# Step 0 of a top-p graph layer: one ScalarE search point instead of two, the second weighed by VectorE

## The chip, the cores and the metric

The kernel runs on one core of one Trainium2 chip. Its time is the device time of one execution in microseconds (us). Five engines work beside each other: TensorE (PE in the profile, its weight loads PEld), VectorE (DVE), ScalarE (ACT), GpSimd (POOL) and SyncE (SP), which issues the transfers. They meet only at semaphores.

## The reference

`x` is 4096 x 256, `adj` is 4096 x 4096. After a layer norm and a relu, two steps (`s` = 0 and 1) each make a new attention matrix and apply it:

```python
def _adj_from_feats(Xa, W1, W2, W3):
    logits = (Xa @ W1) @ W2 @ (Xa @ W3).T
    # softmax of each row; keep the largest entries until their mass reaches P_NUC = 0.9,
    # the entry that crosses 0.9 included; everything else becomes 0; softmax again
    ...
for s in range(2):
    A = _adj_from_feats(Xa, W1, W2, W3)
    Xf = Rf @ Xf                     # Rf, Rb: adj + I with rows or columns scaled
    Xb = Rb @ Xb
    Xa = A @ Xa
    Z = Z + (Xf @ U1[s] + Xb @ U2[s] + Xa @ U3[s])
return x + layer_norm(h + Z) * gamma + beta
```

So for each of the 4096 rows a threshold has to be found exactly: the 0.9 quantile of the row's mass, with no sort.

## The kernel before, in words

Rows are worked in `T` = 32 tiles of 128. A tile's row of 4096 probabilities lies in `probs[:, b]`, with `BUFS` = 3 buffers, so three tiles are under way at once. In the steady part of step 0, while TensorE works on tile t (function `tile` of `attend`, eight stages k = 0 to 7):

- **TensorE** transposes 4 blocks of tile t's kept probabilities per stage (`transposes`, L837), multiplies them with the nodes (`weighted`, L848), and between the two does pieces of the product with adj for tile t + 3 (`adj_piece`, L825). `ADJ_AT` puts pieces 0 and 1 at k = 0, 2 at k = 1, 3 at k = 2, and so on to piece 6 at k = 5 and piece 7 at k = 6. After k = 2 and k = 5 it makes half of the logits of tile t + 3 (`logit_rows`, L811 and L812).
- **ScalarE** copies each transposed batch out of PSUM (`to_sbuf`, L667), at k = 0 also the finished rows of tile t - 1 (`new_rows`, L675), and after the copies of the stages in `PASS_AT` it does one pass over the row of tile t + 2 (`search_pass`): pass 0 and 1 are Exp (L618, L622), 2 and 3 are Relu and Sign at the first search point (L645), 4 and 5, at k = 5 and 6, Relu and Sign at the second point. The accumulated Relu and Sign give the mass above the point and the count.
- **GpSimd** has two jobs in one order (`tile0`). `add_columns` adds up the columns of each piece of adj (L414, L418, L419). `newton` makes the next search point out of a Relu and Sign pair: e = 0 after pass 3 (the new point is written at L435, its negative at L436, which releases ScalarE's pass 4 through `point_set`), e = 1 after pass 5 (L438, which releases VectorE through `search_done`).
- **VectorE** works one tile ahead (`choose(t + 1)`): `find_cut` from the points (L1079 to L1128), `isolate`, which keeps what lies below the cut in one pass over the row (L1189), takes the 8 largest of each of 16 segments and 32 of these in order, then `keep` (L1319), one more pass, and `masked`, for which TensorE's first transposes of tile t + 1 (stage k = 7 of tile t) wait. Between these it takes logits out of PSUM (`evacuate`, L1031) and then the adj rows (`read_adj`, L1040), both for tile t + 3. If a row of the tile isn't settled by 32 candidates, the branch `resolve` does further passes.
- **SyncE** loads adj in pieces of 256 KB into a ring of `RING` = 4 buffers. The load of piece n waits until TensorE has used piece n - 4 and, in step 0, until GpSimd has added it up:

```python
sp.wait_ge(adj_used, n + (1 - RING))
if s == 0:
    sp.wait_ge(cols_added, n + (1 - RING))
```

In what follows the mark of a tile is the start of its `new_rows` copy (L675), which comes right after TensorE's last product for the tile before.

Of the kernel before, what the change touches and what calls it, by code (L numbers as in the profile page):

```python
# [11 lines left out]
ALU = mybir.AluOpType  # L12
# [24 lines left out]
BUFS = 3  # L37
BODY = (T - 5) // BUFS
LEADS = (3, 1)
POINTS = (2, 3)  # L40
AIMS = ((12.0, 14.0), (16.0, 16.0, 16.0, 18.0))
ROUNDS_OF_8 = (4, 6)
NSEG = 16
# [13 lines left out]
FAR = 1e5  # L57
SLACK = 4e-6
PASSES = tuple(2 + 2 * n for n in POINTS)
PASS_AT = ((0, 1, 2, 3, 5, 6), (0, 1, 2, 3, 4, 5, 6, 7))  # L60
V_OUT = 6
INVERT_AT = 1
V_DVE = T // 2
# [29 lines left out]
def build(nc, x, adj_t, W1, W2, W3, U1, U2, U3, gamma, beta, out):  # L93
    ctx = ExitStack()
    with ctx:
# [126 lines left out]
        logits_free = sem("logits_free")  # L222
        negmax_ready = sem("negmax_ready")
        passes_done = sem("passes_done")
        point_set = sem("point_set")
        search_done = sem("search_done")
        masked = sem("masked")
        tr_full = sem("tr_full")
# [163 lines left out]
        def _(pool):  # L392
# [26 lines left out]
                        pool.tensor_tensor(out=mine, in0=mine, in1=low, op=ALU.add).then_inc(cols_added, 1)  # L419
                    seq.renew()  # L420

            def newton(u, b, e):

                goal, mass, move, slope, grow = (step[:, k:k + 1] for k in range(5))
                pool.wait_ge(passes_done, passed(u, 0) + (4 + 2 * e))
                carry_wait()
                seq.mark(pool.tensor_scalar(goal, sums[:, b, 0:1], P_NUC, None, ALU.mult))
                seq(pool.tensor_scalar(mass, signs[:, b, e:e + 1], 0.5, AIMS[0][e] + N / 2, ALU.mult, ALU.add))
                seq(pool.tensor_scalar(mass, mass, points[:, b, e:e + 1], relus[:, b, e:e + 1], ALU.mult, ALU.add))
                seq(pool.tensor_scalar(move, mass, goal, rates[:, b:b + 1], ALU.subtract, ALU.mult))  # L430
                seq(pool.tensor_scalar(move, move, 1.0, -1.0, ALU.min, ALU.max))
                seq(pool.tensor_scalar(slope, move, 0.5, 1.0, ALU.mult, ALU.add))
                seq(pool.tensor_scalar(grow, slope, move, 1.0, ALU.mult, ALU.add))
                if e == 0:
                    seq.mark(pool.tensor_scalar(points[:, b, 1:2], grow, points[:, b, 0:1], BELOW_1, ALU.mult, ALU.min))  # L435
                    pool.tensor_scalar(minus[:, 1:2], grow, minus[:, 0:1], -BELOW_1, ALU.mult, ALU.max).then_inc(point_set, 1)  # L436
                else:
                    pool.tensor_scalar(points[:, b, 2:3], grow, points[:, b, 1:2], BELOW_1, ALU.mult, ALU.min).then_inc(search_done, 1)  # L438
                seq.renew()

            def tile0(t, b, last=False):
                if not last:
                    add_columns(t + LEADS[0], range(5))
                    newton(t + 2, (b + 2) % BUFS, 0)
                    add_columns(t + LEADS[0], range(5, NPIECE))
                    newton(t + 2, (b + 2) % BUFS, 1)
                elif t + 2 < T:
                    newton(t + 2, (b + 2) % BUFS, 0)
                    newton(t + 2, (b + 2) % BUFS, 1)

            pool.wait_ge(q_done, NGROUP)
            add_columns(0, range(NPIECE))
            for u in range(1, LEADS[0]):
                newton(u - 1, u - 1, 0)
                add_columns(u, range(RING))
                newton(u - 1, u - 1, 1)
                add_columns(u, range(RING, NPIECE))
            tile0(0, 0)
            tile0(1, 1)
            for i in range(BODY):  # L460
# [100 lines left out]
        def _(act):  # L561
# [42 lines left out]
            def search_pass(s, t, b, k):  # L604

                log_z, neg_log_z, spread, log_spread, root, lead, point0 = (guess[:, j:j + 1] for j in (0, 2, 3, 4, 5, 6, 7))
                next1, next2, left, gain, half = (guess[:, j:j + 1] for j in (8, 9, 10, 11, 12))
                rate = rates[:, b:b + 1]
                z, z_half = sums[:, b, 0:1], sums[:, b, 1:2]
                e = k // 2 - 1  # L610
                q = guess_seq
                done = passed(t, s) + k
                if k == 0:
                    act.wait_ge(negmax_ready, t + (T * s + 1))
                    q(act.activation(half, negmax[:, b:b + 1], ACT.Copy, scale=0.5))
                    if not isinstance(t, int) or t + s > 0:
                        act.wait_ge(passes_done, done)
                    act.activation(dump[:, :], probs[:, b, :], ACT.Exp, bias=half, scale=-0.5,  # L618
                                   accum_out=z_half).then_inc(passes_done, 1)
                elif k == 1:  # L620
                    act.wait_ge(passes_done, done)
                    act.activation(probs[:, b, :], probs[:, b, :], ACT.Exp, bias=negmax[:, b:b + 1], scale=-1.0,  # L622
                                   accum_out=z).then_inc(passes_done, 1)
                    act.wait_ge(passes_done, done + 1)
                    q(act.activation(guess[:, 0:2], sums[:, b, :], ACT.Ln, scale=1.0 / N))
                    q.mark(act.activation(spread, guess[:, 1:2], ACT.Identity, scale=-2.0, bias=log_z))
                    q(act.activation(neg_log_z, log_z, ACT.Identity, scale=-1.0, bias=fixed[:, 1:2]))
                    q(act.activation(log_spread, spread, ACT.Ln, scale=1.0, bias=fixed[:, 0:1]))
                    q.mark(act.activation(root, log_spread, ACT.Exp, scale=0.5))
                    q(act.activation(rate, log_spread, ACT.Exp, scale=0.5, bias=neg_log_z))  # L630
                    q(act.activation(lead, root, ACT.Identity, scale=-QUANTILE, bias=log_z))
                    if s:
                        q.mark(act.activation(point0, spread, ACT.Identity, scale=2.0, bias=lead))
                    q(act.activation(points[:, b, 0:1], spread, ACT.Exp, scale=2.0, bias=lead))
                    q.mark(act.activation(minus[:, 0:1], points[:, b, 0:1], ACT.Copy, scale=-1.0))
                    if s:
                        q.mark(act.activation(next1, root, ACT.Identity, scale=-2 * P_NUC / DENSITY, bias=point0))
                        q.mark(act.activation(next2, root, ACT.Identity, scale=-4 * P_NUC / DENSITY, bias=point0))
                    q.wait()
                else:  # L640
                    act.wait_ge(passes_done, done)
                    if s == 0 and e and k % 2 == 0:
                        act.wait_ge(point_set, t + 1)
                    func, into = ((ACT.Relu, relus), (ACT.Sign, signs))[k % 2]
                    act.activation(dump[:, :], probs[:, b, :], func, bias=minus[:, e:e + 1],  # L645
                                   accum_out=into[:, b, e:e + 1]).then_inc(passes_done, 1)
                    if s and k % 2 and e < 2:
                        log_next = (next1, next2)[e]
                        point = points[:, b, e + 1:e + 2]
                        act.wait_ge(passes_done, done + 1)  # L650
                        q(act.activation(left, signs[:, b, e:e + 1], ACT.Identity, scale=0.5, bias=fixed[:, 2 + e:3 + e]))
                        q(act.activation(gain, left, ACT.Identity, scale=points[:, b, e:e + 1], bias=relus[:, b, e:e + 1]))
                        if e == 0:
                            q.mark(act.activation(next2, gain, ACT.Identity, scale=rate, bias=next2))
                        q(act.activation(left, gain, ACT.Identity, scale=rate, bias=log_next))
                        q(act.activation(left, left, ACT.Relu, scale=-1.0, bias=fixed[:, 4:5]))
                        q(act.activation(point, left, ACT.Exp, scale=-1.0, bias=fixed[:, 4:5]))
                        q(act.activation(minus[:, e + 1:e + 2], point, ACT.Copy, scale=-1.0))
                q.renew()
# [288 lines left out]
        def _(dve):  # L948
# [74 lines left out]
            for s in range(2):  # L1023
# [114 lines left out]
                def find_cut(b, q):  # L1138

                    signed_sums(b, q)  # L1140
                    upper_end(b, q)
                    if s == 0:
                        place_cut(points[:, b, 2:3], q)
                        return
                    lower_end(b, q)
                    between(q, AIMS[1][2])
                    whole = probs[:, b, :].rearrange("p (k n) -> p k n", k=NSEG)
                    q(v.scalar_tensor_tensor(out=window[:, :, 0:SEG], in0=whole, scalar=new[:, 0:1],  # L1148
                                             in1=whole, op0=ALU.is_ge, op1=ALU.mult, accum_out=new[:, 2:3]))
                    q(v.tensor_tensor(new[:, 1:2], new[:, 2:3], target, ALU.subtract))  # L1150
                    to_ends(q)
                    between(q, AIMS[1][3])
                    place_cut(new[:, 0:1], q)

                def next_point(q, edge=EDGE):
# [133 lines left out]
                def resolve(b, q):  # L1289
# [1 line left out]

                    whole = probs[:, b, :].rearrange("p (k n) -> p k n", k=NSEG)
                    q(v.tensor_tensor(whole, whole, window[:, :, 0:SEG], ALU.max))
                    if s == 0:
                        lower_end(b, q)
                    v.tensor_copy(new[:, 0:1], cut)
                    q(v.tensor_tensor(upper, sums[:, b, 0:1], below, ALU.subtract))
                    q(v.tensor_tensor(new[:, 1:2], upper, target, ALU.subtract))
# [133 lines left out]
```

## Time and profile before

| what | value |
|---|---|
| median of 3 runs | 3281.62 us (3279.96 to 3285.23) |
| profiled execution, time | 3280.33 us |
| its span | 3278.5 us |
| busy: PE, DVE, ACT, POOL | 92%, 79%, 73%, 41% |
| mean granted TensorE clock | 0.97 |
| mean of one logits evacuation (L1031, two per half) | 1221 ns |

Shares of busy time are means over stages that differ. The first 97 us are projections; step 0's tiles run from about 181 to 1454 us, step 1 follows. A timeline row gives start, duration, engine, line, operation, tile written and read, count, and in brackets how long the engine sat idle before it and what ended the wait.

### The profile page before, as it was taken

To read this page: it belongs to the slowest core of one execution; us is meant where nothing else is said; L and a number is where in the kernel's file an instruction comes from. 1 tells how busy PE (TensorE), PEld (TensorE's weight loads), DVE (VectorE), ACT (ScalarE), POOL (GpSimd) and SP (SyncE) were. 2 spreads that over 40 slices of the span, in tenths; PEclk is the share of its full clock that TensorE was granted. 3 is DMA by queue.
4 is the path that set the end of the run, shared out by engine and by line. 5 is a ranking of instruction groups with operands and counts; after the bars stand their busy time and mean duration, and the time that the engine had idled before them with its cause. 6 is when DMAs were issued, how large, how long until landed. Compare 5 with 4: busy or idle time off the path is not lost.

```text
span 3278.5 us, 40934 instructions
## 1 busy us (share of the span) xinstructions
PE 3013.1 (92%) x12064; PEld 2085.0 (64%) x12064; DVE 2577.6 (79%) x7750; ACT 2390.7 (73%) x2934; POOL 1328.4 (41%) x2143
## 2 busy tenths in 40 slices
PE   5859991999999999889999999999999999999997
PEld 2558781887887787754445666666666666666665
DVE  3267779777777777734528999999999999999995
ACT  4547771777777777736747888888888888888881
POOL 0357764577676776501440122222222223223223
PEclk8889995999999999989999999999999999999999
DMA  3211110111111111001011111111111111111110
GB/s 121 76 56 62 63 59 10 56 62 61 61 56 65 56 62 64 27 23 60 22 40 57 49 59 56 49 59 56 49 59 55 52 56 56 52 56 56 52 55 27
DMA packets 126649, 177.92 MB, mean 54 GB/s; under 512 B 13920, under 2 KB 60768, under 8 KB 126304
## 3 DMA queue, kind: packets, MB, share of 16 engines
q1 hardware_dynamic: 126304, 174.31, 16.1%
q8 instruction: 96, 1.57, 0.2%
q14 instruction: 249, 2.04, 0.2%
HBM read 157.48 MB, written 16.78 MB: 53 GB/s over the span
## 4 chain that ended last, share of the span: by engine, by line
DVE 40%; PE 18%; ACT 18%; issue 17%; POOL 6%; SPq 0%; DMA 0%; DVEq 0%; ACTq 0%; POOLq 0%
ACT dump L645 9%; DVE scratch L1229 6%; PE acc L848 5%; DVE scratch L1189 5%; PE sx L825 5%; DVE shared L1194 4%; DVE scratch L1148 4%; ACT probs L622 4%; POOL minus L436 3%; DVE probs L1031 3%; PE sx L899 2%; PE acc L899 2%; DVE shared L1203 2%; DVE shared L1201 2%; PE logits L789 1%
## 5 line engine op out<-in xcount | busy, mean ns | idle before, releaser
L645 ACT ACTIVATE dump<-probs,minus 128x4096 int8<-128x4096 f32 x320 | 1184.9, 3703 | 193.6 <-POOL minus L436 193.1
L848 PE MATMUL acc<-nodes,xt 128*128 128x256 f32 x4096 | 987.8, 384 | 67.2 <-ACT xt L667 63.1
L848 PEld LDWEIGHTS acc<-nodes,xt 128*128 128x128 f32 x4096 | 771.4, 191 | 293.2 <-issue 101.6
L825 PE MATMUL sx<-big,adj_ring 128*128 128x512 f32 x2048 | 917.5, 594 | 8.3 <-DVE parts L1050 7.4
L825 PEld LDWEIGHTS sx<-big,adj_ring 128*128 128x128 f32 x2048 | 372.0, 190 | 400.0 <-issue 387.1
L667 ACT ACTIVATE xt<-tr 128x512 f32<-128x512 f32 x512 | 297.8, 591 | 383.0 <-PE tr L837 359.4
L825 PE MATMUL sx<-nodes,adj_ring 128*128 128x257 f32 x2048 | 487.4, 384 | 14.5 <-DMA adj_ring<-adj_t_dram 12.5
L825 PEld LDWEIGHTS sx<-nodes,adj_ring 128*128 128x128 f32 x2048 | 377.2, 192 | 64.5 <-DMA adj_ring<-adj_t_dram 11.6
L837 PE MATMUL tr<-ident,probs 128*128 128x128 f32 x2048 | 309.8, 274 | 104.3 <-DVE small L1340 104.3
L414 POOL TENSOR_TENSOR parts<-adj_ring 128x256 f32<-128x256 f32 x256 | 310.3, 1212 | 203.9 <-DVE probs L1005 95.5
L1031 DVE TENSOR_SCALAR_CACHE_REDUCE probs<-logits 128x1024 f32<-128x1024 f32 x256 | 305.2, 1221 | 73.1 <-PE logits L812 71.2
L837 PEld LDWEIGHTS tr<-ident,probs 128*128 128x128 f32 x2048 | 256.6, 141 | 163.7 <-DVE small L1340 106.3
L1194 DVE MAX8 shared<-scratch 128x8 f32<-128x256 f32 x960 | 319.1, 412 | 0.0
L1189 DVE SCALAR_TENSOR_TENSOR scratch<-probs,small 128x4096 f32<-128x4096 f32 x64 | 302.8, 4731 | 2.3
L397 POOL TENSOR_TENSOR pads<-ident 128x1 f32<-128x1 f32 x96 | 128.4, 1338 | 380.9 <-ACT dump L645 285.8
L618 ACT ACTIVATE dump<-probs,guess 128x4096 int8<-128x4096 f32 x64 | 237.5, 3710 | 2.1
L622 ACT ACTIVATE probs<-probs,small 128x4096 f32<-128x4096 f32 x64 | 236.8, 3700 | 0.1
L811 PE MATMUL logits<-k_stack,q_tile 128*128 128x512 f32 x512 | 227.2, 444 | 8.2 <-DMA q_tile<-q_dram 7.0
L511 POOL TENSOR_TENSOR small<-bn 128x1 f32<-128x1 f32 x32 | 6.1, 191 | 556.3 <-DVE bn L1056 556.3
L1229 DVE MATCH_REPLACE8 scratch<-shared,scratch 128x264 f32<-128x264 f32 x512 | 206.5, 428 | 0.0
L812 PE MATMUL logits<-k_stack,q_tile 128*128 128x512 f32 x512 | 202.2, 395 | 0.0
L493 POOL TENSOR_TENSOR parts<-big,rinv 128x256 f32<-128x256 f32 x32 | 19.6, 614 | 344.2 <-DMA parts<-base_dram 344.1
(282 smaller groups left out, 3768.4 us busy)
## 6 DMA issues: line engine op xcount, KB each, us to landing
adj_ring<-adj_t_dram SPq DMA_DIRECT2D x512, 256.0 KB, 2.7
q_dram<-probs SPq DMA_DIRECT2D x32, 256.0 KB, 2.5
q_tile<-q_dram SPq DMA_DIRECT2D x64, 128.0 KB, 2.8
nodes<-x_in_dram SPq DMA_DIRECT2D x4, 1024.0 KB, 9.6
base_dram<-parts SPq DMA_DIRECT2D x32, 128.0 KB, 1.7
parts<-base_dram SPq DMA_DIRECT2D x32, 128.0 KB, 2.2
x_in<-x_in_dram SPq DMA_DIRECT2D x32, 128.0 KB, 2.0
out_dram<-x_in SPq DMA_DIRECT2D x32, 128.0 KB, 2.9
```

Source lines behind the costliest of these rows:

```text
L414: seq(pool.tensor_tensor(out=cols_part[:, :, :], in0=piece[:, :, 0:64], in1=piece[:, :, 64:128], op=ALU.add))
L618: act.activation(dump[:, :], probs[:, b, :], ACT.Exp, bias=half, scale=-0.5, accum_out=z_half).then_inc(passes_done, 1)
L622: act.activation(probs[:, b, :], probs[:, b, :], ACT.Exp, bias=negmax[:, b:b + 1], scale=-1.0, accum_out=z).then_inc(passes_done, 1)
L645: act.activation(dump[:, :], probs[:, b, :], func, bias=minus[:, e:e + 1], accum_out=into[:, b, e:e + 1]).then_inc(passes_done, 1)
L667: act.activation(xt[:, k % 2, :], tr[:, k % 2, :], ACT.Copy).then_inc(xt_ready, 1)
L825: ins = nc.tensor.matmul(sx[:, 0:width], adj_ring[:, k % RING, c, :], src[:, ch, 0:width], start=ch == 0, stop=ch == T - 1)
L837: ins = nc.tensor.transpose(tr[:, k % 2, j * P:(j + 1) * P], probs[:, b, (k * TB + j) * P:(k * TB + j + 1) * P], ident[:, :])
L848: ins = nc.tensor.matmul(acc[:, 0:D], xt[:, k % 2, j * P:(j + 1) * P], nodes[:, ch, 0:D], start=ch == 0, stop=ch == T - 1)
L1031: v.tensor_scalar(probs[:, b, k * LW:(k + 1) * LW].rearrange("p (j n) -> p j n", j=2), logits[:, pair, :], -1.0, None, ALU.mult, ALU.min, ...
L1189: q(v.scalar_tensor_tensor(out=window[:, :, 0:SEG], in0=whole, scalar=cut, in1=whole, op0=ALU.is_lt, op1=ALU.mult, accum_out=below))
L1194: v.max(cand[:, 8 * k:8 * k + 8], window[:, k, 0:SEG])
L1229: q.mark(v.match_replace(window[:, k, 0:SEG + PAD], cand_left[:, 8 * k:8 * k + 8], window[:, k, 0:SEG + PAD], 0.0))
```

## The change

In step 0 ScalarE does one Relu and Sign pair instead of two, at k = 2 and 3, and none at k = 5 and 6; `point_set` is gone. GpSimd does one `newton` per tile instead of two. In `tile0` it stood after piece 4 of `add_columns` (and the second after piece 7); now the only one stands after piece 1. VectorE's `find_cut` now, in step 0 too, computes the lower end of the bracket, weighs the row at the new point with a pass of its own (in the changed kernel L1140), moves one end of the bracket there and interpolates. Step 1 is as it was.

```diff
-POINTS = (2, 3)
+POINTS = (1, 3)
...
-PASS_AT = ((0, 1, 2, 3, 5, 6), (0, 1, 2, 3, 4, 5, 6, 7))
+PASS_AT = ((0, 1, 2, 3), (0, 1, 2, 3, 4, 5, 6, 7))
...
-                if e == 0:
-                    seq.mark(pool.tensor_scalar(points[:, b, 1:2], grow, points[:, b, 0:1], BELOW_1, ALU.mult, ALU.min))
-                    pool.tensor_scalar(minus[:, 1:2], grow, minus[:, 0:1], -BELOW_1, ALU.mult, ALU.max).then_inc(point_set, 1)
-                else:
-                    pool.tensor_scalar(points[:, b, 2:3], grow, points[:, b, 1:2], BELOW_1, ALU.mult, ALU.min).then_inc(search_done, 1)
+                pool.tensor_scalar(points[:, b, 1:2], grow, points[:, b, 0:1], BELOW_1, ALU.mult, ALU.min).then_inc(search_done, 1)
...
             def tile0(t, b, last=False):
                 if not last:
-                    add_columns(t + LEADS[0], range(5))
-                    newton(t + 2, (b + 2) % BUFS, 0)
-                    add_columns(t + LEADS[0], range(5, NPIECE))
-                    newton(t + 2, (b + 2) % BUFS, 1)
-                elif t + 2 < T:
-                    newton(t + 2, (b + 2) % BUFS, 0)
-                    newton(t + 2, (b + 2) % BUFS, 1)
+                    add_columns(t + LEADS[0], range(2))
+                if t + 2 < T:
+                    newton(t + 2, (b + 2) % BUFS)
+                if not last:
+                    add_columns(t + LEADS[0], range(2, NPIECE))
...
             for u in range(1, LEADS[0]):
-                newton(u - 1, u - 1, 0)
-                add_columns(u, range(RING))
-                newton(u - 1, u - 1, 1)
-                add_columns(u, range(RING, NPIECE))
+                add_columns(u, range(NPIECE))
+                newton(u - 1, u - 1)
...
                     signed_sums(b, q)
                     upper_end(b, q)
+                    lower_end(b, q)
                     if s == 0:
-                        place_cut(points[:, b, 2:3], q)
-                        return
-                    lower_end(b, q)
-                    between(q, AIMS[1][2])
+                        near = points[:, b, 1:2]
+                        v.tensor_scalar(new[:, 0:1], hi[:, 0:1], 0.9995, near, ALU.mult, ALU.min)
+                        q(v.tensor_scalar(least, lo[:, 0:1], 1.0005, None, ALU.mult))
+                        q(v.tensor_tensor(new[:, 0:1], new[:, 0:1], least, ALU.max))
+                    else:
+                        between(q, AIMS[1][2])
...
                     to_ends(q)
-                    between(q, AIMS[1][3])
+                    between(q, AIMS[s][-1])
                     place_cut(new[:, 0:1], q)
```

On GpSimd, in a steady tile of step 0 before the change, the end of the column sum of piece 4 (its load is the semaphore `adj_loaded0`) stands ahead of the first `newton` (L397 is its first instruction):

```order
L414 TENSOR_TENSOR parts<-adj_ring 128x256 [waits cols_added,adj_loaded0]
L418 TENSOR_TENSOR parts<-parts 128x4x32 [waits pool_seq]
L419 TENSOR_TENSOR parts<-parts 128x128 [waits pool_seq]
L91 ISA [waits pool_seq]
L397 TENSOR_TENSOR pads<-ident 128x1 [waits passes_done]
L427 TENSOR_SCALAR step<-sums 128x1
```

After the change (the lines have moved up by one) piece 1 (`adj_loaded1`) is added up ahead of `newton`:

```order
L413 TENSOR_TENSOR parts<-adj_ring 128x256 [waits cols_added,adj_loaded1]
L417 TENSOR_TENSOR parts<-parts 128x4x32 [waits pool_seq]
L418 TENSOR_TENSOR parts<-parts 128x128 [waits pool_seq]
L91 ISA [waits pool_seq]
L396 TENSOR_TENSOR pads<-ident 128x1 [waits passes_done]
L426 TENSOR_SCALAR step<-sums 128x1
```

and behind `newton`'s last instruction (the new point, released as `search_done`) comes piece 2 (`adj_loaded2`):

```order
L431 TENSOR_SCALAR step<-step 128x1 [waits pool_seq]
L432 TENSOR_SCALAR step<-step 128x1 [waits pool_seq]
L433 TENSOR_SCALAR points<-step,points 128x1 [waits pool_seq]
L91 ISA [waits pool_seq]
L413 TENSOR_TENSOR parts<-adj_ring 128x256 [waits cols_added,adj_loaded2]
```

So pieces 2, 3 and 4 have moved from ahead of the wait for pass 3 to behind it. On ScalarE, before, the two passes of the second point stand between the copies of k = 4 and 5 (x2), k = 6, and k = 7 and the next k = 0 (x2):

```order
L645 ACTIVATE dump,signs<-probs,minus 128x4096 [waits passes_done]
L667 ACTIVATE xt<-tr 128x512 [waits xt_used,tr_full] x2
L645 ACTIVATE dump,relus<-probs,minus 128x4096 [waits point_set,passes_done]
L667 ACTIVATE xt<-tr 128x512 [waits xt_used,tr_full]
L645 ACTIVATE dump,signs<-probs,minus 128x4096 [waits passes_done]
L667 ACTIVATE xt<-tr 128x512 [waits xt_used,tr_full] x2
L675 ACTIVATE big<-acc,small 128x256 [waits xt_used]
```

After it, five copies stand together and nothing is between them:

```order
L634 ACTIVATE dump,relus<-probs,minus 128x4096 [waits passes_done]
L656 ACTIVATE xt<-tr 128x512 [waits xt_used,tr_full]
L634 ACTIVATE dump,signs<-probs,minus 128x4096 [waits passes_done]
L656 ACTIVATE xt<-tr 128x512 [waits xt_used,tr_full] x5
L664 ACTIVATE big<-acc,small 128x256 [waits xt_used]
```

The first four passes have kept their places.

## Rows read from the trace of the kernel before

**Rows 1.** The page: the span.
```profile
span 3278.5 us, 40934 instructions
```

**Rows 2.** Timeline, ScalarE: marks of tiles, and one released pass.
```profile
470.58 0.47 ACT L675 ACTIVATE big<-acc,small 128x256 f32<-128x256 f32 x1 [1.60 <-PE acc L848]
580.36 0.47 ACT L675 ACTIVATE big<-acc,small 128x256 f32<-128x256 f32 x1 [2.82 <-PE acc L848]
...
805.46 0.47 ACT L675 ACTIVATE big<-acc,small 128x256 f32<-128x256 f32 x1 [1.60 <-PE acc L848]
...
832.80 3.71 ACT L645 ACTIVATE dump<-probs,minus 128x4096 int8<-128x4096 f32 x1 [6.69 <-POOL minus L436]
...
843.35 0.47 ACT L675 ACTIVATE big<-acc,small 128x256 f32<-128x256 f32 x1 [1.60 <-PE acc L848]
...
878.74 0.47 ACT L675 ACTIVATE big<-acc,small 128x256 f32<-128x256 f32 x1 [1.14 <-PE acc L848]
...
1371.76 0.47 ACT L675 ACTIVATE big<-acc,small 128x256 f32<-128x256 f32 x1 [1.60 <-PE acc L848]
```

**Rows 3.** Timeline, VectorE, two steady tiles: search begins, keep passes.
```profile
806.00 0.15 DVE L1079 TENSOR_SCALAR small<-sums 128x1 f32<-128x1 f32 x1 [6.49 <-POOL points L438]
...
828.16 4.48 DVE L1319 SCALAR_TENSOR_TENSOR probs<-probs,small 128x4096 f32<-128x4096 f32 x1
...
866.19 4.48 DVE L1319 SCALAR_TENSOR_TENSOR probs<-probs,small 128x4096 f32<-128x4096 f32 x1
```

**Rows 4.** Timeline, GpSimd, the same two tiles.
```profile
825.19 0.19 POOL L397 TENSOR_TENSOR pads<-ident 128x1 f32<-128x1 f32 x1 [5.39 <-ACT dump L645]
...
828.17 4.54 POOL L436 TENSOR_SCALAR minus<-step,minus 128x1 f32<-128x1 f32 x1
...
840.86 0.19 POOL L397 TENSOR_TENSOR pads<-ident 128x1 f32<-128x1 f32 x1 [2.48 <-ACT dump L645]
...
843.83 0.73 POOL L414 TENSOR_TENSOR parts<-adj_ring 128x256 f32<-128x256 f32 x1
...
845.18 0.46 POOL L419 TENSOR_TENSOR parts<-parts 128x128 f32<-128x128 f32 x1
...
866.06 0.29 POOL L436 TENSOR_SCALAR minus<-step,minus 128x1 f32<-128x1 f32 x1
```

**Rows 5.** Timeline, TensorE, tile marked 805.46: piece 6 and the last stage.
```profile
829.22 1.91 PE L825 MATMUL sx<-nodes,adj_ring 128*128 128x257 f32 x8
...
841.32 2.00 PE L848 MATMUL acc<-nodes,xt 128*128 128x256 f32 x8 [1.74 <-ACT xt L667]
```

**Rows 6.** Timeline, VectorE in step 1: lower end, weighing pass, cut.
```profile
2420.34 0.15 DVE L1102 TENSOR_SCALAR ends<-sums 128x1 f32<-128x1 f32 x1
...
2422.38 4.49 DVE L1148 SCALAR_TENSOR_TENSOR scratch<-probs,bracket 128x4096 f32<-128x4096 f32 x1
...
2429.22 0.21 DVE L1124 TENSOR_SCALAR bracket<-bracket 128x1 f32<-128x1 f32 x1
```

**Rows 7.** Timeline, GpSimd and TensorE, ahead of the first tile.
```profile
169.06 0.46 POOL L419 TENSOR_TENSOR parts<-parts 128x128 f32<-128x128 f32 x1
...
172.41 8.62 PE L825 MATMUL sx<-nodes,adj_ring 128*128 128x257 f32 x32 [9.22 <-DMA adj_ring<-adj_t_dram]
```

**Rows 8.** Timeline, TensorE after gaps.
```profile
134.22 8.90 PE L825 MATMUL sx<-nodes,adj_ring 128*128 128x257 f32 x32 [1.98 <-DVE rinv L1042]
...
1402.50 3.78 PE L848 MATMUL acc<-nodes,xt 128*128 128x256 f32 x8 [5.96 <-ACT xt L667]
...
1432.16 1.11 PE L837 MATMUL tr<-ident,probs 128*128 128x128 f32 x4 [7.48 <-DVE small L1340]
```

**Rows 9.** A window: length, TensorE busy (count), granted clock, DMA share, GB/s.
```profile
134.50:137.50 3.00, 3.00 (x8) 0.50 0.00 0
```

**Rows 10.** Timeline, VectorE, ahead of the first tile.
```profile
181.06 0.42 DVE L1040 TENSOR_TENSOR big<-sx,nodes 128x256 f32<-128x256 f32 x1 [29.03 <-PE sx L825]
...
205.49 0.16 DVE L1340 RECIPROCAL small<-small 128x1 f32<-128x1 f32 x1
```

More of the change, by code:

```diff
@@ L224, in build @@
         passes_done = sem("passes_done")
-        point_set = sem("point_set")
         search_done = sem("search_done")
@@ L420, in add_columns, with newton @@
                     seq.renew()
-            def newton(u, b, e):
+            def newton(u, b):
                 goal, mass, move, slope, grow = (step[:, k:k + 1] for k in range(5))
-                pool.wait_ge(passes_done, passed(u, 0) + (4 + 2 * e))
+                pool.wait_ge(passes_done, passed(u, 0) + PASSES[0])
                 carry_wait()
                 seq.mark(pool.tensor_scalar(goal, sums[:, b, 0:1], P_NUC, None, ALU.mult))
-                seq(pool.tensor_scalar(mass, signs[:, b, e:e + 1], 0.5, AIMS[0][e] + N / 2, ALU.mult, ALU.add))
-                seq(pool.tensor_scalar(mass, mass, points[:, b, e:e + 1], relus[:, b, e:e + 1], ALU.mult, ALU.add))
+                seq(pool.tensor_scalar(mass, signs[:, b, 0:1], 0.5, AIMS[0][0] + N / 2, ALU.mult, ALU.add))
+                seq(pool.tensor_scalar(mass, mass, points[:, b, 0:1], relus[:, b, 0:1], ALU.mult, ALU.add))
                 seq(pool.tensor_scalar(move, mass, goal, rates[:, b:b + 1], ALU.subtract, ALU.mult))
@@ L641, in search_pass @@
                     act.wait_ge(passes_done, done)
-                    if s == 0 and e and k % 2 == 0:
-                        act.wait_ge(point_set, t + 1)
                     func, into = ((ACT.Relu, relus), (ACT.Sign, signs))[k % 2]
@@ L1293, in resolve @@
                     q(v.tensor_tensor(whole, whole, window[:, :, 0:SEG], ALU.max))
-                    if s == 0:
-                        lower_end(b, q)
                     v.tensor_copy(new[:, 0:1], cut)
```

## The prediction

> **What bounds the kernel now.** The page gives the span [rows 1] and says that TensorE is busy 92% of it, which is not the bound of step 0. I read step 0 tile by tile instead, by the marks on ScalarE's timeline. Steady tiles repeat at 37.9 us (805.46 to 843.35), but one takes 35.39 (843.35 to 878.74) [rows 2]. The reader should ask what differs between these two. In the slow one GpSimd's last `newton` instruction, L436, starts at 828.17, 0.01 us after VectorE's pass over a whole row (L1319, 828.16), and lasts 4.54 us, as long as that pass; in the other it starts at 866.06, 0.13 us ahead of the pass (866.19), and lasts 0.29 [rows 3, 4]. L436 releases ScalarE's pass 4, which in the slow tile has cost ScalarE 6.69 us of idling [rows 2]; its copies for TensorE stand behind that pass, so TensorE waits 1.74 us in the last stage [rows 5]. So a steady tile now costs 37.9 = TensorE's own 35.4 + about 2.5 lost to a GpSimd instruction shut out by a VectorE pass. VectorE isn't the bound: it idles 6.49 us a tile until GpSimd's second point [rows 3]. One tile holds the `resolve` branch: 470.58 to 580.36, 109.8 us [rows 2]. From `masked` of tile 0 (205.49 + 0.16 = 205.65) [rows 10] to the mark of tile 29 (1371.76) [rows 2] it is 1166.1 us for 29 tiles (0 to 28), the last that carry adj work.
>
> **What is removed.** Two ScalarE passes of 3.71 us [rows 2] a tile, one `newton`, and the wait for the point. None of it is worth its busy time; what it is worth is the 2.5 us above, down to 35.4. That is the most that step 0's tiles can gain: 29 x 2.5 = 73 us.
>
> **What is added on VectorE.** Step 1 shows the same lines. From L1102 to the weighing pass 2.04 us, from the pass to L1124 6.84 [rows 6]. In step 0 three instructions stand where step 1 interpolates with eight, so I take 1.2 instead of 2.04 (bounds 0.8 and 2.04). Sum 1.2 + 6.84 = 8.1 us a tile (7.6 to 8.9). VectorE's tile is now at most 37.9 - 6.49 = 31.4; with 8.1 it is at most 39.5. Built up from pieces it is less: search start to keep 22.16, keep 4.5 [rows 3], evacuation of the second half 2.5, `read_adj` 0.5, sum 29.7, with 8.1 some 37.8. So VectorE alone would put the tile between 37.8 and 39.5, and takes all of the 2.5 us back.
>
> **What the move of `newton` does.** This term decides. GpSimd now stops after piece 1 and waits for ScalarE's pass 3. Those first four passes haven't moved, so the wait ends where it ends today: 825.19 - 805.46 = 19.73 us after the mark [rows 2, 4]. Then `newton`, 840.86 to 843.83 = 2.97; then piece 2, 843.83 to 845.18 + 0.46 = 1.81 [rows 4]; so piece 2 is added up at mark + 24.51. Queued behind that in SyncE's order is the load of piece 6 (ring of 4), and behind it TensorE's stage 5. From the end of such an addition to the first product with the piece loaded behind it: 172.41 - (169.06 + 0.46) = 2.89 [rows 7]. Piece 6 can be used at mark + 27.40. TensorE wants it at 829.22 - 805.46 = 23.76 [rows 2, 5] (nothing before that is stalled, and nothing before that changes). It waits 3.64 us in every tile. Before the change this wait isn't there, since pieces 2 to 4 were added up ahead of `newton`, and the wait for pass 3 only held back pieces that TensorE wants a tile later.
>
> From the start of piece 6 to the next mark an unstalled tile needs 35.39 - 23.76 = 11.63, which gives 27.40 + 11.63 = 39.0. That is above VectorE's 37.8, so VectorE's new work is hidden behind the ring, and the ring is the bound. No circle helps: the mark starts ScalarE's passes, passes, `newton`, piece 2, load, piece 6, stages 5 to 7 and the next mark are one chain. Piece 7 needs piece 3 added: 24.51 + 1.95 + 2.89 = 29.4, wanted later, at 33.1, so it adds nothing unless VectorE's keep pass shuts piece 3 out.
>
> **The clock.** TensorE's granted clock fell to 0.50, which is 1.2 of 2.4 GHz, when it went on after 1.98 us without work [rows 8, 9], and the 32 matmuls took 8.90 us where four pieces at full clock would take 4 x 1.74 = 7.0: 1.9 lost. After 5.96 us the 8 matmuls of a stage took 3.78 [rows 8], against 2.00 after 1.74 us, where it hadn't fallen [rows 5]: 1.8 lost. My gap of 3.64 lies between two that fell, so I add 1.8 a tile (0 to 2.4). The tile: 39.0 + 1.8 = 40.85 us.
>
> **Start and end.** Ahead of tile 0 VectorE waits 29.03 us for the adj rows of tile 2 and begins at 181.06 [rows 10]; GpSimd's waits for ScalarE held that ring up. With both tiles' columns added in one go the products follow TensorE: 134.22 + 8.90 + 7.0 for tile 1, 0.7 between them and 13.9 for tile 2, so 165: 16 us earlier (0 to 16). `choose(0)` grows by 8.1. Net -7.9. In tile 0 ScalarE's first pass starts 1.2 us later than a mark would have it: +1.2. The `resolve` tile keeps its extra: it comes from one row of tile 8 with more than 32 candidates under its cut. Working the search through on the reference's inputs I get that one row with the old rule and with the new one, since its upper end is the same point; cost 109.8 - 37.9 = 72, less some 2 for the slack that `masked` gains: +70. Behind tile 28 nothing of the ring is left: two choices of 24.2 + 8.1 us, begun 3.5 ahead of the mark, end 61 us behind it, where now it is 1432.1 - 1371.76 = 60.3 [rows 2, 8], or 58 if they run as smoothly as without GpSimd beside them: -1.
>
> **Sum.** 29 x 40.85 = 1184.7; + 1.2 + 70 = 1255.9; less 1166.1 gives +89.8; -7.9 and -1: +80.9 us. The profiled execution took 3280.33 us (1.3 under the median of the runs), so 3361; against the median **3362 us**, 2.4% slower.
>
> **A rule on GpSimd and VectorE.** The row first: 4.54 against 0.29 us for the same instruction, by whether it starts 0.01 behind or 0.13 ahead of the pass [rows 3, 4]. The Trainium skill, SBUF — State Buffer, section "SBUF: two separate sides", says that the two share a port pair that is an exclusive lock: whichever starts first has it for its whole instruction, and the other blocks fully. By that rule this change carries one more such pass a tile, three instead of two, and any of them can fall on the new chain; the rows agree with the rule.
>
> **Rivals.**
> 1. *The clock doesn't fall*, since TensorE is busy otherwise; after 1.74 us it hadn't fallen [rows 5]. Tile 39.0: -1.8 x 29 = -52, so 3310. Still slower. Against it: it fell after 1.98 [rows 8].
> 2. *Faster: VectorE is the bound, and piece 6 isn't late.* This needs mark + 24.51 to come 3.6 us sooner, which only an earlier pass 3 could give; it decides once the ring's 39.0 falls under VectorE's 37.8. At 37.8: 29 x 37.8 + 71 = 1167, so +1 - 8.9 = -8, and at an uncontended 36.5 -46: 3235 to 3274, say 3262. For it: the whole 6.69 us wait goes away.
> 3. *Slower still: a pass shuts piece 2 out.* VectorE's choice begins 3.5 us ahead of the mark (adj done at 36.7 of 40.85, 0.5 to read it), and its keep pass starts 22.16 + 8.1 = 30.3 later or, without GpSimd beside it, 28.6: at mark + 25.1 to 26.8. Piece 2's last addition starts at mark + 24.05. If the pass came 1.1 us earlier than my lowest, it would cost 4.5 a tile, from there on in every tile, since both hang on the mark: +131, 3492.
> 4. *The search does another number of `resolve` branches:* 70 us each, 3292 with none, 3432 with two.
>
> **Numbers.** My forecast 0.64, its own range 3345 to 3378 (clock 1.8 to 2.4, start 0 to 16). Rival 1 0.10, rival 2 0.13, rival 3 0.08, rival 4 0.05. The range runs from 3262 to 3385, which leaves out the faster half of rival 2, rival 3 and part of 4. Less than 0.2% (6.6 us) is not told from no change here. Faster 0.13 (rival 2 and a rare sum with rival 4), the same 0.04, slower 0.83.
>
> **What would show it.** On TensorE's timeline, an idle time of 3.6 us ahead of piece 6 in each tile of step 0, put down to the transfer of `adj_ring`, with that piece at clock 0.50 behind it; marks 40.9 apart; no ScalarE wait for GpSimd; VectorE waiting for TensorE's logits or adj instead of for GpSimd; the first choice at about 165 instead of 181; one `resolve`. I am wrong if that gap isn't there, if it is there with the clock at 1.00 (rival 1), if marks are under 37.9 apart (rival 2), or if an addition of piece 2 lasts some 5 us (rival 3).

## The result

The changed kernel takes 3346.65 us (3345.38 to 3348.3, 4 runs) against 3281.55 before (4 runs): ratio 1.0197, interval [1.0179, 1.0215], 2.0% slower. The forecast was 3362 us, 2.4% slower.

### The profile page after: what moved, and what is told of

Same layout as the page of the kernel before. It is cut to its first block, busy times and chain, and to the rows that moved or that the text cites. A ratio compares the mean times of both kernels' runs of the same rounds, so it can differ in the third digit from the quotient of the medians.

```text
span 3346.1 us, 41216 instructions
## 1 busy us (share of the span) xinstructions
PE 3040.3 (91%) x12064; PEld 2110.4 (63%) x12064; DVE 2816.1 (84%) x8544; ACT 2159.5 (65%) x2806; POOL 1224.9 (37%) x1823
## 4 chain that ended last, share of the span: by engine, by line
DVE 42%; PE 25%; ACT 14%; issue 12%; POOL 4%; DMA 3%; SPq 0%; DVEq 0%; ACTq 0%; POOLq 0%
PE sx L814 8%; ACT dump L634 7%; PE acc L837 7%; DVE scratch L1221 6%; DVE scratch L1181 5%; DVE shared L1186 5%; DVE scratch L1140 4%; DVE probs L1020 3%; ACT probs L613 3%; DMA adj_ring<-adj_t_dram 2%; PE sx L888 2%; PE acc L888 2%; DVE shared L1195 2%; DVE shared L1193 2%; PE tr L826 1%
## 5 line engine op out<-in xcount | busy, mean ns | idle before, releaser
L634 ACT ACTIVATE dump<-probs,minus 128x4096 int8<-128x4096 f32 x256 | 947.7, 3702 | 0.5 <-ACT minus L626 0.3
L837 PEld LDWEIGHTS acc<-nodes,xt 128*128 128x128 f32 x4096 | 784.3, 194 | 229.7 <-issue 101.4
L814 PE MATMUL sx<-nodes,adj_ring 128*128 128x257 f32 x2048 | 513.9, 399 | 98.0 <-DMA adj_ring<-adj_t_dram 95.4
L814 PEld LDWEIGHTS sx<-nodes,adj_ring 128*128 128x128 f32 x2048 | 390.5, 199 | 158.0 <-DMA adj_ring<-adj_t_dram 102.3
L413 POOL TENSOR_TENSOR parts<-adj_ring 128x256 f32<-128x256 f32 x256 | 275.5, 1076 | 152.1 <-DVE probs L994 94.8
L1140 DVE SCALAR_TENSOR_TENSOR scratch<-probs,bracket 128x4096 f32<-128x4096 f32 x64 | 294.8, 4607 | 2.3
L800 PE MATMUL logits<-k_stack,q_tile 128*128 128x512 f32 x512 | 227.3, 444 | 8.3 <-DMA q_tile<-q_dram 7.1
L418 POOL TENSOR_TENSOR parts<-parts 128x128 f32<-128x128 f32 x248 | 222.9, 899 | 19.4
```

Source lines behind the costliest of these rows:

```text
L413: seq(pool.tensor_tensor(out=cols_part[:, :, :], in0=piece[:, :, 0:64], in1=piece[:, :, 64:128], op=ALU.add))
L814: ins = nc.tensor.matmul(sx[:, 0:width], adj_ring[:, k % RING, c, :], src[:, ch, 0:width], start=ch == 0, stop=ch == T - 1)
L837: ins = nc.tensor.matmul(acc[:, 0:D], xt[:, k % 2, j * P:(j + 1) * P], nodes[:, ch, 0:D], start=ch == 0, stop=ch == T - 1)
```

## The profile after, read against the one before

The page: the span, the busy times, and the two groups in which the change is seen.

```profile
span 3346.1 us, 41216 instructions
...
PE 3040.3 (91%) x12064; PEld 2110.4 (63%) x12064; DVE 2816.1 (84%) x8544; ACT 2159.5 (65%) x2806; POOL 1224.9 (37%) x1823
...
L634 ACT ACTIVATE dump<-probs,minus 128x4096 int8<-128x4096 f32 x256 | 947.7, 3702 | 0.5 <-ACT minus L626 0.3
...
L814 PE MATMUL sx<-nodes,adj_ring 128*128 128x257 f32 x2048 | 513.9, 399 | 98.0 <-DMA adj_ring<-adj_t_dram 95.4
```

The same two groups in the page of the kernel before:

```profile
L645 ACT ACTIVATE dump<-probs,minus 128x4096 int8<-128x4096 f32 x320 | 1184.9, 3703 | 193.6 <-POOL minus L436 193.1
...
L825 PE MATMUL sx<-nodes,adj_ring 128*128 128x257 f32 x2048 | 487.4, 384 | 14.5 <-DMA adj_ring<-adj_t_dram 12.5
```

The span is 67.6 us longer than in [rows 1]. ScalarE did 64 passes fewer and no longer waits for GpSimd (0.5 us of idling in all, from 193.6). In its place TensorE has 95.4 us of idling ahead of the products with adj, put down to their transfer; the same group had 12.5 before. The waits of the steady stretch, 300 to 1400 us, name the same pair (total, times, longest; 26 waits for the 26 tiles of the stretch that do piece 6):

```profile
PE sx L814 <- DMA adj_ring<-adj_t_dram: 86.9, 26, 4.0
```

A reader who stops here would blame the transfer. GpSimd's timeline shows who kept the load from being issued. This is the tile marked 955.40; L413, L417 and L418 are the three instructions of one addition, and the rows are `newton`'s first, piece 2's three and the first of piece 4:

```profile
975.12 0.20 POOL L396 TENSOR_TENSOR pads<-ident 128x1 f32<-128x1 f32 x1 [14.14 <-ACT dump L634]
...
978.09 0.73 POOL L413 TENSOR_TENSOR parts<-adj_ring 128x256 f32<-128x256 f32 x1
978.90 0.46 POOL L417 TENSOR_TENSOR parts<-parts 128x128 f32<-128x128 f32 x1
979.43 0.45 POOL L418 TENSOR_TENSOR parts<-parts 128x128 f32<-128x128 f32 x1
...
981.95 4.79 POOL L413 TENSOR_TENSOR parts<-adj_ring 128x256 f32<-128x256 f32 x1
```

GpSimd, which had nothing to do for 14.14 us but wait for ScalarE's pass 3, starts `newton` at mark + 19.72 (before: 19.73, [rows 4]) and has piece 2 added up at 979.43 + 0.45 = mark + 24.48. TensorE's timeline, piece 6 in three tiles that follow each other:

```profile
903.11 2.01 PE L814 MATMUL sx<-nodes,adj_ring 128*128 128x257 f32 x8 [3.24 <-DMA adj_ring<-adj_t_dram]
...
942.02 3.37 PE L814 MATMUL sx<-nodes,adj_ring 128*128 128x257 f32 x8 [3.28 <-DMA adj_ring<-adj_t_dram]
...
982.48 2.88 PE L814 MATMUL sx<-nodes,adj_ring 128*128 128x257 f32 x8 [3.15 <-DMA adj_ring<-adj_t_dram]
```

In the last of them piece 6 starts at mark + 27.08, 2.60 us behind the end of piece 2's addition. That is the shortest of the steady tiles: their median is 27.25, and 2.76 behind the addition. The windows of these pieces (length, busy, granted clock, DMA share, GB/s) show what the gap does to the clock:

```profile
903.20:904.90 1.70, 1.70 (x8) 1.00 0.72 212
942.10:945.30 3.20, 3.20 (x9) 0.56 0.39 125
982.50:985.30 2.80, 2.80 (x9) 0.67 0.43 142
```

And ScalarE's marks, which answer to [rows 2]:

```profile
480.74 0.47 ACT L664 ACTIVATE big<-acc,small 128x256 f32<-128x256 f32 x1 [1.14 <-PE acc L837]
591.64 0.47 ACT L664 ACTIVATE big<-acc,small 128x256 f32<-128x256 f32 x1 [2.28 <-PE acc L837]
...
875.94 0.47 ACT L664 ACTIVATE big<-acc,small 128x256 f32<-128x256 f32 x1 [1.14 <-PE acc L837]
914.80 0.47 ACT L664 ACTIVATE big<-acc,small 128x256 f32<-128x256 f32 x1 [1.14 <-PE acc L837]
955.40 0.47 ACT L664 ACTIVATE big<-acc,small 128x256 f32<-128x256 f32 x1 [1.14 <-PE acc L837]
995.86 0.47 ACT L664 ACTIVATE big<-acc,small 128x256 f32<-128x256 f32 x1 [1.14 <-PE acc L837]
...
1439.54 0.47 ACT L664 ACTIVATE big<-acc,small 128x256 f32<-128x256 f32 x1 [1.14 <-PE acc L837]
```

Most steady tiles take 40.5 to 40.8 us. Four of them take 38.9, among them 875.94 to 914.80, the tile whose piece 6 ran at clock 1.00 after the same gap. The `resolve` tile takes 110.9. VectorE's timeline: it starts at 164.17 instead of 181.06 [rows 10], and in the steady tiles it waits for TensorE's logits, not for GpSimd:

```profile
164.17 0.42 DVE L1029 TENSOR_TENSOR big<-sx,nodes 128x256 f32<-128x256 f32 x1 [14.27 <-PE sx L814]
...
196.39 0.17 DVE L1330 RECIPROCAL small<-small 128x1 f32<-128x1 f32 x1
...
981.68 4.47 DVE L1309 SCALAR_TENSOR_TENSOR probs<-probs,small 128x4096 f32<-128x4096 f32 x1
...
988.96 1.23 DVE L1020 TENSOR_SCALAR_CACHE_REDUCE probs<-logits 128x1024 f32<-128x1024 f32 x1 [2.44 <-PE logits L801]
```

Its keep pass (981.68) falls on piece 4, whose first instruction lasts 4.79 us (981.95 above), and nothing waits for that. It starts at mark + 26.28, 1.8 us after piece 2's addition has ended.

## The experiments

Theory (ring): the cost is GpSimd's piece 2, queued behind `newton`, and through the ring TensorE's piece 6. Rivals: VectorE's added pass is the cost; or the place of `newton` costs by way of the search. What the kernel before loses is, by the theory, the shut-out of L436. Times are medians, and ratios are to the kernel before, run on the same chip. The experiments ran on three chips, on which the kernel before took 3281.2 to 3283.7 us, so a difference between two experiments can be off by some 2 us.

**1. `newton` back behind piece 4.**

```diff
-                    add_columns(t + LEADS[0], range(2))
+                    add_columns(t + LEADS[0], range(5))
...
-                    add_columns(t + LEADS[0], range(2, NPIECE))
+                    add_columns(t + LEADS[0], range(5, NPIECE))
```

> The changed kernel with GpSimd's newton behind piece 4 again instead of behind piece 1; all else as changed. Ring theory: the load of piece 6 no longer stands behind newton, the 3.2 us gap ahead of piece 6 and the clock loss behind it go, and the tile falls from 40.65 us to VectorE's own 37 to 38.5; 29 tiles give 3346 - 29 x 2.2 to 3.6 = 3240 to 3285, likeliest 3265. Rival (VectorE's added pass is the cost, the ring only shows the wait): the tile stays at 40 or more, 3335 to 3350.

3279.36 us, ratio 0.9986 [0.9976, 0.9996]. The whole loss goes with this one place in GpSimd's order. Tiles now vary between 35.7 and 40.3 us, 38.0 in the mean, and TensorE waits no more for adj; it waits for VectorE's keep, whose last instruction (L1330) is `masked`:

```profile
647.42 0.66 PE L826 MATMUL tr<-ident,probs 128*128 128x128 f32 x4 [3.14 <-DVE small L1330]
...
685.40 0.66 PE L826 MATMUL tr<-ident,probs 128*128 128x128 f32 x4 [1.11 <-DVE small L1330]
```

So this is the kernel the change would be without its misplaced `newton`: the 2.5 us a tile that ScalarE's wait had cost are won and spent again on VectorE; experiment 4 tests the last part.

**2. Only piece 2 moved back.**

```diff
-                    add_columns(t + LEADS[0], range(2))
+                    add_columns(t + LEADS[0], range(3))
...
-                    add_columns(t + LEADS[0], range(2, NPIECE))
+                    add_columns(t + LEADS[0], range(3, NPIECE))
```

> The changed kernel with only piece 2 moved back ahead of GpSimd's newton (pieces 0, 1 and 2 ahead of it). Ring theory: piece 2 is the one whose place counts; piece 7, loaded behind piece 3, is wanted 5.8 us after piece 6 and is there by then, so this is as good as moving all three back: marks 37.9 apart in the mean, 3270 to 3290. Rival (it takes the whole of GpSimd's slack, so each piece counts): 3300 to 3320.

3265.48 us, ratio 0.995 [0.9933, 0.9966], 4.5 us under the range foretold and better than moving three pieces. Up to 837 us tiles of 35.4 and about 40 take turns; from there on they repeat at 37.3:

```profile
948.78 0.47 ACT L664 ACTIVATE big<-acc,small 128x256 f32<-128x256 f32 x1 [1.14 <-PE acc L837]
986.09 0.47 ACT L664 ACTIVATE big<-acc,small 128x256 f32<-128x256 f32 x1 [1.14 <-PE acc L837]
1023.39 0.47 ACT L664 ACTIVATE big<-acc,small 128x256 f32<-128x256 f32 x1 [1.14 <-PE acc L837]
```

One piece of eight, moved across one wait, is worth 81 us. Why this one settles at 37.3 where the first varies about 38.0 I have not settled.

**3. VectorE's added work taken out, GpSimd's order as changed.**

```diff
+                    if s == 0:
+                        place_cut(points[:, b, 1:2], q)
+                        return
...
-                        q(v.tensor_scalar(flag[:, 0:1], tie_count, 1.5, ratio, ALU.is_ge, ALU.add))
+                        q(v.tensor_scalar(flag[:, 0:1], tie_count, 1e9, 0.0, ALU.is_ge, ALU.mult))
```

This kernel leaves part of the search out: the cut is put at the first new point, and the second line of the edit keeps the `resolve` branch from being taken, so the 70 us of that tile are gone too.

> The changed kernel without VectorE's weighing pass, lower end and interpolation in step 0 (the cut is put at the first Newton point) and with step 0's resolve branch never taken: it leaves out that part of the search. GpSimd's order as changed. Ring theory: marks of steady tiles stay 40.6 us apart (38.9 where the clock doesn't fall), since VectorE isn't on the chain; the total falls only by the resolve branch (70) and by 8 at the first choice and some 10 at the end, to 3255 to 3270. Rival (VectorE's 8 us a tile are the cost): marks fall to 37.9 or below, total 3170 to 3190.

3396.34 us, ratio 1.0343 [1.0323, 1.0364]: with less work, slower by 50 us than the changed kernel, and neither expectation held. Tiles take 44.4 to 46.3 us, 4.7 more in the mean than the steady tiles of the changed kernel. Here are GpSimd's and TensorE's rows of the tile marked 1004.61, and VectorE's:

```profile
1027.28 0.73 POOL L413 TENSOR_TENSOR parts<-adj_ring 128x256 f32<-128x256 f32 x1
1028.09 4.51 POOL L417 TENSOR_TENSOR parts<-parts 128x128 f32<-128x128 f32 x1
```

```profile
1036.13 3.59 PE L814 MATMUL sx<-nodes,adj_ring 128*128 128x257 f32 x8 [7.59 <-DMA adj_ring<-adj_t_dram]
```

```profile
1027.24 5.04 DVE L1312 SCALAR_TENSOR_TENSOR probs<-probs,small 128x4096 f32<-128x4096 f32 x1
```

Relieved of its pass, VectorE begins its keep pass at mark + 22.6 instead of + 26.3, and that is on top of piece 2's addition, whose second instruction lasts 4.51 us instead of 0.46. The gap ahead of piece 6 is 7.59 us. That is the prediction's third rival, met from the other side. Together with experiments 1 and 5 it rules the first rival theory out: VectorE's added work wasn't on the chain, and its place mattered more than its length. The Trainium skill, SBUF — State Buffer, section "SBUF: two separate sides", says that VectorE and GpSimd share a pair of ports as an exclusive lock, and that of a VectorE instruction with two SBUF inputs and a GpSimd instruction that reads SBUF the one that starts first keeps it for its whole length. The lengths agree with a lock: GpSimd's L413 takes its usual 0.73 us, the pass takes 5.04 instead of 4.47, as if it had waited for the end of L413, and then L417 ends 0.3 us after the pass. The recorded starts alone don't show it, since the pass's is 0.04 us ahead of L413's.

**4. The same VectorE work out, `newton` behind piece 4** (the edits of experiments 1 and 3 together).

> The changed kernel with newton behind piece 4, and without VectorE's weighing pass, lower end and interpolation in step 0 and without its resolve branch (part of the search is left out). If VectorE's 8 us are what holds the a_cols5 kernel at 37.9 a tile, the tile falls to TensorE's 35.4 and the total to 3279 - 29 x 2.5 - 70 - 8 - 14 = 3105 to 3130. If something else holds it (TensorE, the ring), the tile stays near 37.9: 3180 to 3200. If a keep pass of VectorE again falls on newton with something waiting behind it, above that.

3108.65 us. Steady tiles repeat at 35.4, TensorE's own:

```profile
862.08 0.47 ACT L664 ACTIVATE big<-acc,small 128x256 f32<-128x256 f32 x1 [1.14 <-PE acc L837]
897.44 0.47 ACT L664 ACTIVATE big<-acc,small 128x256 f32<-128x256 f32 x1 [1.14 <-PE acc L837]
```

So VectorE's added work is what held experiment 1 at 38: it is the second bound, hidden in the changed kernel behind the ring.

**5. GpSimd's order alone, in the kernel before.**

```diff
-                    add_columns(t + LEADS[0], range(5))
+                    add_columns(t + LEADS[0], range(2))
...
-                    add_columns(t + LEADS[0], range(5, NPIECE))
+                    add_columns(t + LEADS[0], range(2, NPIECE))
```

> The kernel before with one thing of the change: GpSimd's tile0 adds pieces 0 and 1, then newton for the first point, then pieces 2 to 7, then newton for the second. Ring theory: piece 2 is added up behind newton, at mark + 24.5 at the earliest and 4.5 later where a VectorE pass shuts GpSimd out, so the tile becomes 41 to 45.4 us instead of 37.9: 3370 to 3500, likeliest 3460. Rival (only VectorE's added work costs): no change, 3275 to 3290.

3510.77 us, ratio 1.0692 [1.067, 1.0713], 11 us above the range foretold. Tiles of 45.5 and 46.6 us take turns. In the tile marked 962.40, GpSimd, VectorE and TensorE:

```profile
985.10 0.29 POOL L436 TENSOR_SCALAR minus<-step,minus 128x1 f32<-128x1 f32 x1
985.36 4.91 POOL L414 TENSOR_TENSOR parts<-adj_ring 128x256 f32<-128x256 f32 x1
```

```profile
985.22 4.48 DVE L1319 SCALAR_TENSOR_TENSOR probs<-probs,small 128x4096 f32<-128x4096 f32 x1
```

```profile
994.29 3.80 PE L825 MATMUL sx<-nodes,adj_ring 128*128 128x257 f32 x8 [7.96 <-DMA adj_ring<-adj_t_dram]
```

Without anything of the change but this order the loss is 227 us (3510.77 - 3283.73 on the same chip): the ring's gap and, since the keep pass falls on piece 2 here too, its 4.5 us. The pass starts at mark + 22.8 here and at + 26.3 in the changed kernel, where VectorE's longer work has moved it out of the way.

**6. The lock of the kernel before, undone by exchanging two instructions.**

```diff
                 if e == 0:
-                    seq.mark(pool.tensor_scalar(points[:, b, 1:2], grow, points[:, b, 0:1], BELOW_1, ALU.mult, ALU.min))
                     pool.tensor_scalar(minus[:, 1:2], grow, minus[:, 0:1], -BELOW_1, ALU.mult, ALU.max).then_inc(point_set, 1)
+                    seq.mark(pool.tensor_scalar(points[:, b, 1:2], grow, points[:, b, 0:1], BELOW_1, ALU.mult, ALU.min))
```

> The kernel before with the last two instructions of the first newton exchanged: minus, which releases ScalarE's pass, is written first, then the point. Lock theory: it starts 0.28 us earlier, ahead of VectorE's keep pass, so it isn't shut out, and the steady tile falls from 37.9 to 35.4: 3281 - 24 x 2.5 = 3210 to 3225. Rival (ScalarE's wait comes from its own or TensorE's work, and the lock only coincides): 3275 to 3285. Second rival: VectorE's pass moves earlier with it and still shuts it out: 3281.

3216.98 us, ratio 0.9797 [0.9781, 0.9813]. Tiles repeat at 35.4 (884.95, 920.31, 955.68). GpSimd's, VectorE's, ScalarE's and TensorE's rows of one tile:

```profile
942.78 0.30 POOL L435 TENSOR_SCALAR minus<-step,minus 128x1 f32<-128x1 f32 x1
943.05 4.56 POOL L436 TENSOR_SCALAR points<-step,points 128x1 f32<-128x1 f32 x1
```

```profile
943.05 4.48 DVE L1319 SCALAR_TENSOR_TENSOR probs<-probs,small 128x4096 f32<-128x4096 f32 x1
```

```profile
943.17 3.71 ACT L645 ACTIVATE dump<-probs,minus 128x4096 int8<-128x4096 f32 x1 [2.19 <-POOL minus L435]
```

```profile
953.75 1.90 PE L848 MATMUL acc<-nodes,xt 128*128 128x256 f32 x8
```

The shut-out is still there, 4.56 us, but it falls on the point, for which no other engine waits, and `minus` starts 0.27 us before it and lasts 0.30. ScalarE's idling ahead of pass 4 falls from 6.69 us [rows 2] to 2.19, and TensorE's 1.74 us in the last stage [rows 5] are gone: what the change wins by dropping the wait, two exchanged lines win too.

**7. Piece 6 wanted later, GpSimd's order as changed.**

```diff
-ADJ_AT = ((0, 1), (2,), (3,), (4,), (5,), (6,), (7,), ())
+ADJ_AT = ((0, 1), (2,), (3,), (4,), (5,), (), (6,), (7,))
```

> The changed kernel with nothing altered on GpSimd: TensorE does piece 6 at k = 6 and piece 7 at k = 7 instead of k = 5 and 6 (both steps). Ring theory: piece 6 is then wanted some 4 us later, behind the products and logits of k = 5, and is there; the gap and the clock loss go, the tile is VectorE's 37.9 or a little more, since the adj rows reach VectorE 2 us later: 3265 to 3300. Rival (newton's place itself costs, by way of the search): stays at 3335 to 3350.

3349.06 us, ratio 1.0206 [1.0188, 1.0223], where 3265 to 3300 was foretold. Step 0 did end earlier (last mark 1468.73 against 1519.70), but the table serves step 1 too, and step 1 lost what step 0 had won. The same edit for step 0 alone:

```diff
+ADJ_AT_0 = ((0, 1), (2,), (3,), (4,), (5,), (), (6,), (7,))
...
-                            for piece in ADJ_AT[k]:
+                            for piece in (ADJ_AT_0 if s == 0 else ADJ_AT)[k]:
```

> The same edit as in a_late6, in step 0 alone; step 1 keeps its old order of pieces. In a_late6 step 0 ended at 1468.7 us against 1519.7 in the changed kernel, and what followed took 53 us longer. If that was the moved pieces of step 1, this kernel has the first and not the second: 3346 - 51 = 3290 to 3300. If what follows is longer for another reason (an earlier end of step 0 given back later), it stays at 3345.

3295.81 us, ratio 1.0044 [1.0027, 1.0061]: 51 us faster than the changed kernel with GpSimd's order untouched. TensorE's waits of 300 to 1400 us no longer name the transfer of adj, but `masked` (here L1331; the longest is the `resolve` tile's):

```profile
PE tr L827 <- DVE small L1331: 134.3, 26, 77.4
```

So the place of `newton` costs by way of the piece that TensorE wants too early. The kernel stays 16 to 30 us behind experiments 1 and 2: its steady tiles take 38.4 us in the mean against 38.0 and 37.5, and its `resolve` tile 115.9 against 112.2. The late pieces bring the adj rows to VectorE later, but whether that is all of it, no run shows.

**8. The best of both.** The exchange of experiment 6, with the change's order of GpSimd in the stretch ahead of tile 0:

```diff
             for u in range(1, LEADS[0]):
-                newton(u - 1, u - 1, 0)
-                add_columns(u, range(RING))
-                newton(u - 1, u - 1, 1)
-                add_columns(u, range(RING, NPIECE))
+                add_columns(u, range(NPIECE))
+                if u == 1:
+                    newton(0, 0, 0)
+            newton(0, 0, 1)
+            newton(1, 1, 0)
+            newton(1, 1, 1)
```

> The kernel before with minus ahead of the point, and with the columns of tiles 1 and 2 added up ahead of the waits for ScalarE in the stretch ahead of tile 0 (the change's start). Steady tiles 35.4 as with the exchange alone; the first choice begins at about 170 instead of 181, and the whole is 8 to 12 us faster than the exchange alone: 3204 to 3210.

3204.48 us, ratio 0.9766 [0.9749, 0.9782]: faster than both kernels, 2.3% under before and 4.2% (3204.48 / 3346.65) under the change.

## Why the prediction was right, and where it wasn't

The direction, the mechanism and most of the size held, each step against its measured value:

| step | predicted | measured |
|---|---|---|
| `newton` starts, mark + | 19.73 | 19.72 |
| piece 2 added up, mark + | 24.51 | 24.48 |
| piece 6 starts, mark + | 27.40 | 27.1 to 27.5, once 27.9 |
| gap ahead of piece 6 | 3.64 | 3.15 to 3.52, once 3.98 |
| VectorE's keep pass starts, mark + | 25.1 to 26.8 | 26.3 to 26.8, once 27.7 |
| a tile where the clock doesn't fall | 39.0 | 38.9 |
| a tile where it falls | 40.85 | 40.2 to 41.9, most 40.5 to 40.8 |
| `masked` of tile 0 | 197.8 | 196.56 |
| `resolve` tile | 40.85 + 70 | 110.9 |
| `masked` of tile 0 to mark 29 | 1255.9 | 1243.0 |
| mark 29 to the last mark, against before | -1 | -2.6 |
| span | +80.9 | +67.6 |

What was mis-sized is the sum over the tiles, 12.9 us too high, and in it above all the clock term. I charged 1.8 us to all 29 tiles. It was paid in most, but four steady tiles ran without it (4 x 1.95 = 8 us), and so did tile 0, whose gap ahead of piece 6 was 1.84 us (1.7). Its piece ran at clock 1.00:

```profile
225.21 2.01 PE L814 MATMUL sx<-nodes,adj_ring 128*128 128x257 f32 x8 [1.84 <-DMA adj_ring<-adj_t_dram]
...
225.30:227.00 1.70, 1.70 (x8) 1.00 0.72 211
```

The rest, some 3.4 us, is about what the transfer gives: 2.76 us behind the addition in the median instead of 2.89, which was read off a stretch where TensorE had stood still, so 0.13 us a tile. The start gave 1.2 us more than said, the end 1.6, and what follows step 0, where nothing was changed, took 2.4 us longer.

That the measured time lies in the forecast's own range, 3345 to 3378, is in part luck. The bounds given for it (clock 1.8 to 2.4 a tile, start 0 to 16) can give 3362 or more but nothing below: they allow no tile without the clock loss, though five ran without it, and hold neither the shorter transfer nor the shorter start and end.

Rival 1 (the clock doesn't fall) is what happened in four of the 27 steady tiles. Forecast and rival both took the clock to do the same in every tile; it went tile by tile. Rival 3, the pass on piece 2, was missed by the 1.8 us shown above. Rival 2, VectorE as the bound, was real but covered; experiments 1, 2 and 4 laid it bare, at 37.3 to 38.0 us a tile where I had built up 37.8. My expectation for experiment 3 failed because I had priced VectorE's work as a length and not as a position; the prediction had the mechanism as rival 3, asked how much earlier the pass would have to come (to mark + 24.0), and then I took some 8 us of work out ahead of it, which brought it from + 26.3 to + 22.6, without asking again.

## What to carry to other kernels

When work is moved across a wait in an engine's order, ask of each item behind it who wants it and when. The wait that decided here wasn't on any busy engine: GpSimd was at 37% and had nothing to do for 14 us a tile. Two tiles of different length in one trace are worth more than any mean: the 35.39 us tile of the kernel before named both the loss and the cure, two lines exchanged. And an instruction of 0.3 us that releases another engine should be written ahead of its neighbours, and clear of the other engine's long passes.

## What the hardware showed that I had not expected

After gaps of nearly one length, 3.24 and 3.28 us, in tiles that follow each other, TensorE's granted clock once stayed at 1.00 and once fell (0.56 over the piece); after 3.15 us it fell for part of the piece (0.67). So the same gap cost between 0 and about 1.9 us. A gap of 1.84 us in tile 0 cost nothing, where one of 1.98 ahead of tile 0, in the kernel before, had halved the clock [rows 8, 9]. And taking 8 us of VectorE's work out of a tile made the kernel 50 us slower, by moving one pass of 4.5 us onto a GpSimd instruction of 0.46. So the engines don't meet only at semaphores: VectorE and GpSimd also shut each other out, 4.54 against 0.29 us for the same small instruction [rows 4].
